# Chunk 1's key projection by linearity: the token mix left to TensorE

## What was changed

For chunk 1, `Wk @ (hh + tmk * dm)` is computed as `Wk @ hh + (Wk * tmk) @ dm`: VectorE's `mix(0, 1, 0)` is gone, GpSimd once scales the rows of `Wk` into `wk_mixed` (in the storage of a tile that is used much later), and TensorE does eight float32 matmuls into the same two banks where it did four. They stand between the two token-mean products, and two warm matmuls stand ahead of `wkv_out(0)` where there were nine. ScalarE copies chunk 1's keys out earlier in its order, and one of the two token means later. Counts of `mix_ready` are adapted (`MIXED`), and ScalarE's second normalisation, which overwrites `hn`, also waits for the key product.

```diff
-WARM_WKV = 9
+WARM_WKV = 2
+MIXED = 5 * 2
...
+        wk_mixed = x_q[:, :, :, :].rearrange("p c b t -> p (c b t)")[:, 0:2 * FB * D].bitcast(fp32)\
+            .rearrange("p (k n) -> p k n", k=FB)
...
+        def runs(ap):
+            return ap.rearrange("p (i t) -> p i t", t=TOK)
...
+            pool.wait_ge(dma["in_vecs"], 16)
+            pool.wait_ge(dma["in_wk"], 16)
+            for k in range(FB):
+                pool.tensor_scalar(wk_mixed[:, k, :], wk[:, k, :], tmk[:, k:k + 1], 0.0, ALU.mult, ALU.add)\
+                    .then_inc(wk_mixed_ready, 1)
             pool.wait_ge(floor_ready, 1)
...
                 if n == 1:
-                    act.wait_ge(mix_ready, 3 * FB * (c + 1))
+                    act.wait_ge(mix_ready, (3 * FB, MIXED)[c])
+                    act.wait_ge(k_done, c + 1)
...
             hmean_out(0)
-            hmean_out(1)
+            key_out(1)
             sigmoid_out(0, 0)
             centre_out()
-            key_out(1)
+            hmean_out(1)
...
             value_state(0)
-            mix(0, 1, 0)
             logsig(0, 0)
...
+                    pe.wait_ge(mix_ready, FB)
+                    project(wk, xk, KB, k_done, c)
                 else:
                     pe.wait_ge(ln_ready, 2 * CH)
-                pe.wait_ge(mix_ready, 3 * FB * c + FB)
-                project(wk, xk, KB, k_done, c)
+                    pe.wait_ge(hn_ready, FB * CH)
+                    for m in range(FB):
+                        for k in range(FB):
+                            pe.matmul(runs(bank(KB[1] + m)), wk[:, k, m * P:(m + 1) * P], before(hn, 1, k),
+                                      start=(k == 0), stop=False)
+                    pe.wait_ge(wk_mixed_ready, FB)
+                    pe.wait_ge(dm_ready, CH)
+                    for m in range(FB):
+                        for k in range(FB):
+                            last = pe.matmul(bank(KB[1] + m), wk_mixed[:, k, m * P:(m + 1) * P], dm[:, 1, k, :],
+                                             start=False, stop=(k == FB - 1))
+                    last.then_inc(k_done, 1)
...
-                warm(WARM_WKV, 6)
+                warm(WARM_WKV, 2)
...
             embed_mean(0)
+            key_head(1)
             embed_mean(1)
             warm_wkv()
-            key_head(1)
             wkv_out(0)
```

More of the change, by code:

```diff
@@ L182, in build @@
         wneg_ready, wseg_ready, floor_ready = sem("wneg_ready"), sem("wseg_ready"), sem("floor_ready")
+        wk_mixed_ready = sem("wk_mixed_ready")
         wo_sum_ready, wo_shift_ready = sem("wo_sum_ready"), sem("wo_shift_ready")
@@ L1185, in value_head @@
                     pe.wait_ge(hmean_ready, CH)
-                pe.wait_ge(mix_ready, 3 * FB * c + 2 * FB)
+                pe.wait_ge(mix_ready, (2 * FB, MIXED - FB)[c])
                 project(wv, xv, VB, v_done, c)
@@ L1194, in receptance_head @@
                     pe.wait_ge(v_ready, 1)
-                pe.wait_ge(mix_ready, 3 * FB * (c + 1))
+                pe.wait_ge(mix_ready, (3 * FB, MIXED)[c])
                 product(bank(RB[c] + m), wr, xr, m, c, FB).then_inc(r_done, 1)
@@ L1278, in receptance @@
                     pe.wait_ge(ln_ready, 3 * CH)
-                pe.wait_ge(mix_ready, 3 * FB * CH + 2 * FB * c + FB)
+                pe.wait_ge(mix_ready, MIXED + 2 * FB * c + FB)
                 project(wrec, xr, RECB, rec_done, c)
@@ L1285, in keys @@
                     pe.wait_ge(rneg_ready, CH)
-                pe.wait_ge(mix_ready, 3 * FB * CH + 2 * FB * (c + 1))
+                pe.wait_ge(mix_ready, MIXED + 2 * FB * (c + 1))
                 for m in range(m0, m1):
```

## The program it belongs to

```python
h  = layer_norm(x)                 # 16 images x 36 tokens x 256 channels
hh = time_shift(h)                 # token t-1, zero at t = 0
xk = h * tmk + hh * (1 - tmk)      # = hh + tmk * (h - hh)
xv = h * tmv + hh * (1 - tmv)
xr = h * tmr + hh * (1 - tmr)
k, v, sr = xk @ Wk.T, xv @ Wv.T, sigmoid(xr @ Wr.T)
x  = x + (sr * wkv(time_decay, time_first, k, v)) @ Wo.T
```

## Where the time went without the edit

| | before |
|---|---|
| time, median of 3 (range) | 147.65 us (147.55 to 148.34) |
| the profiled execution's own time | 147.78 us |
| its span | 145.5 us |
| mean granted TensorE clock | 0.965 of full speed |
| busy: PE / VectorE / ScalarE / GpSimd | 129.6 / 123.2 / 84.2 / 22.5 us |
| chain that ended last, by engine | PE 52%, DVE 29%, issue 7%, POOL 5%, ACT 5% |

### One profiled run, no edit

How to read it: one execution, slowest core, us unless ns; L and a number is a source line. 1 busy time by engine, 2 the same in 40 slices (tenths; PEclk the granted TensorE clock), 3 DMA queues, 4 the chain that set the end, 5 groups by cost and what they waited for, 6 DMA issues and landing times.

```text
span 145.5 us, 1987 instructions
## 1 busy us (share of the span) xinstructions
PE 129.6 (89%) x675; PEld 101.8 (70%) x675; DVE 123.2 (85%) x230; ACT 84.2 (58%) x165; POOL 22.5 (15%) x48
## 2 busy tenths in 40 slices
PE   6999989999698999999999998999999624849992
PEld 6787757787477777777777776787777423729671
DVE  0656997999999999689999959995759999799982
ACT  0635525977248859760677128956679918994000
POOL 3000000000100000000000000100059914938200
PEclk9999999999999999999999999999999995687999
DMA  5999994000000000000000000000000000000004
GB/s 144 340 387 426 418 416 165 0 0 2 0 0 2 0 0 5 0 0 0 0 0 0 5 0 0 0 0 7 0 0 0 0 0 0 0 5 0 0 0 162
DMA packets 4040, 9.03 MB, mean 62 GB/s; under 512 B 576, under 2 KB 2624, under 8 KB 3776
## 3 DMA queue, kind: packets, MB, share of 16 engines
q1 hardware_dynamic: 3024, 8.03, 14.3%
q10 hardware_dynamic: 1008, 0.90, 1.9%
HBM read 8.34 MB, written 0.59 MB: 61 GB/s over the span
## 4 chain that ended last, share of the span: by engine, by line
PE 52%; DVE 29%; issue 7%; POOL 5%; ACT 5%; DVEq 0%; POOLq 0%; ACTq 0%
PE ps L1119 16%; PE ps L1304 11%; PE ps L1145 5%; POOL front L326 4%; DVE arena L1043 4%; PE ps L1437 3%; PE ps L1227 3%; DVE bmax L668 2%; PE ps L1386 2%; PE ps L1382 2%; PE ps L1381 2%; DVE arena L1095 2%; DVE mx L1047 2%; PE ps L1445 1%; PE ps L1238 1%
## 5 line engine op out<-in xcount | busy, mean ns | idle before, releaser
L1227 PE MATMUL ps<-mean_w 128*128 128x128 f32 x96 | 17.3, 346 | 3.4 <-DVE mx L1075 2.0
L1227 PEld LDWEIGHTS ps<-mean_w 128*128 128x128 f32 x96 | 16.2, 255 | 4.4 <-DVE mx L1075 2.5
L1119 PE MATMUL ps<-xk,wkey 128*128 128x288 f32 x64 | 16.1, 407 | 0.0
L1304 PE MATMUL ps<-front,wval 128*128 128x288 f32 x64 | 16.0, 406 | 0.0
L1119 PEld LDWEIGHTS ps<-xk,wkey 128*128 128x128 f32 x64 | 12.1, 190 | 3.6 <-issue 0.4
L1304 PEld LDWEIGHTS ps<-front,wval 128*128 128x128 f32 x64 | 12.2, 190 | 3.4
L617 ACT ACTIVATE arena<-ps,wrow 128x288 f32<-128x288 f32 x24 | 11.4, 506 | 4.0 <-PE ps L1386 4.0
L1381 PE MATMUL ps<-x_hi,ffn_hi 128*128 128x288 f16 x48 | 12.7, 286 | 0.0
L1382 PE MATMUL ps<-x_hi,ffn_lo 128*128 128x288 f16 x48 | 12.7, 286 | 0.0
L515 ACT ACTIVATE front<-ps 128x288 f32<-128x288 f32 x16 | 6.6, 410 | 8.8 <-PE ps L1119 8.6
L1386 PE MATMUL ps<-x_lo,ffn_hi 128*128 128x288 f16 x48 | 9.8, 286 | 0.0
(11 more groups left out here) (183 smaller groups left out, 316.0 us busy)
## 6 DMA issues: line engine op xcount, KB each, us to landing
wkey<-wkey_dram SPq DMA_DIRECT2D x1, 1024.0 KB, 10.9
wval<-wval_dram SPq DMA_DIRECT2D x1, 1024.0 KB, 12.6
front<-patches_dram ACTq DMA_DIRECT2D x6, 144.0 KB, 4.9
front<-patches_dram SPq DMA_DIRECT2D x1, 864.0 KB, 6.8
front<-wtok_dram SPq DMA_DIRECT2D x6, 128.0 KB, 4.7
ffn_raw<-wgate_dram SPq DMA_DIRECT2D x1, 768.0 KB, 8.8
ffn_raw<-wup_dram SPq DMA_DIRECT2D x1, 768.0 KB, 14.0
ffn_raw<-wdown_dram SPq DMA_DIRECT2D x1, 768.0 KB, 15.4
```

The lines of the kernel that those rows point to most:

```text
L1119: last = pe.matmul(dst, w[:, k, m * P:(m + 1) * P], src[:, c, k, :], start=(k == 0), stop=(k == blocks - 1))
L1227: pe.matmul(ps[:, b, 0:P], mean_w[:, :], mean_w[:, :], start=True, stop=True)
L1304: last = pe.matmul(bank(VALB[c] + m), wval[:, k, m * P:(m + 1) * P], hidden[:, k, c * CT:(c + 1) * CT], start=(k == 0), stop=(k == HK - 1))
```

## Timing with the edit

The edit saved 0.63% of the run time.

| | before | after |
|---|---|---|
| time, median of 14 (range) | 147.88 us (146.94 to 148.81) | 146.86 us (146.03 to 147.54) |
| ratio, 95% interval | | 0.9937 (0.9916 to 0.9957) |
| profiled execution: own time / span | 147.78 / 145.5 us | 146.73 / 144.5 us |
| busy: PE / VectorE / ScalarE / GpSimd | 129.6 / 123.2 / 84.2 / 22.5 us | 128.3 / 122.5 / 84.1 / 23.6 us |

The kernel became faster: 1.02 us by the medians, 0.6 to 1.2 us by the interval of the ratio (0.0043 and 0.0084 of 147.88). Ratios leave out an execution that lies more than 1.5% above the fastest of its kernel, while medians and ranges keep it; there are two, one of the kernel before beside the experiments and one in experiment 3.

The account below looks back on a forecast made before the run. The prediction took VectorE to bound the kernel until 47 us, then TensorE to 86 us. Key mix to log-sigmoid, 0.84 us, less about 0.05 us, gave about 0.8 us: 147.65 - 0.8 = 146.85 us, range 146.4 to 147.6 us.

Parts of the forecast that it names:

- the path: Work that sets the end, forecast on VectorE until 47 us; starting log-sigmoid earlier there was to save about 0.8 us.
- its sum: Whole-kernel forecast: 147.65 us before, less 0.8 us from chunk 1's key mix, gives 146.85 us.
- The way to the other side: First eight half-passes twice as long from shifted reads: output product 0.9 us late, about 148.5 us; chance of slower 0.09.

Follow-up runs that it names:

- experiment 3: The changed kernel with nine warm matmuls instead of two ahead of chunk 0's output product: 147.93 us (median of 11), ratio to the kernel before 1.0012.

## Looking back

### Why the prediction was right

**The main cause.** The kernel is 0.63% faster (146.86 against 147.88 us) because VectorE, which sets the end from the value scan to about 47 us, no longer makes chunk 1's key mix between the value scan and log-sigmoid of chunk 0. Everything from log-sigmoid on moved up by 0.77 us: the output product of chunk 0 starts 5.26 us after the value scan where it was 6.03 us. With only the mix put back on VectorE, the kernel took 147.54 us (0.9996 of the kernel before, which took 147.65 us beside these runs) with the old 6.03 us; with only the mix taken out of the old kernel (the keys then lack the shifted tokens), it took 146.52 us (0.9912) with the new 5.26 us. The forecast let the path run on VectorE all the way to 47 us. That is too simple, though its sum does not use it: in the kernel before, TensorE sets the end up to 13 us, ScalarE from 26.4 to 29.8 us.

**The size.** The forecast took the distance of two starts, key mix to log-sigmoid, 0.84 us, not the mix's busy time of 0.92 us, and took 0.05 us off because ScalarE's negative part (the rectified negative receptance, an input of log-sigmoid) ends a little after VectorE is free. It measured 0.77 us; log-sigmoid started 0.03 us after that input's end, so ScalarE now sets its start. Starts were the right measure, since consecutive VectorE instructions overlap at their ends in these records: the mix's ended at 33.95 us, and log-sigmoid started at 33.87 us.

**The added matmuls.** The forecast had the first token mean, the 16 instructions of the split key product, the second mean and two warm matmuls (filler products of a constant with itself) end at about 36.7 us, just ahead of the output product's operand. In the trace they end at 36.38 us and TensorE waits 0.45 us more. The 12 instructions of a mean start from 26.07 to 28.98 us, 0.2425 us each, where the forecast had 0.25 us. The page "FP8 and Floating Point Precision" of the Trainium skill (section "TensorE Precision Notes") gives float32 four passes, and "TensorE: Matmul & The Clock Gate" (section "Wait — 56ns, not 53.3ns?") N / 2.4 GHz plus about 2.5 ns for a pass at full clock: an estimate of 4 x 122.5 = 490 ns for a 288-column matmul. The trace agrees within about 1%: two records of 0.2425 us, 485 ns.

**The place was needed.** The products fit only because warm matmuls made room: with nine in place of two ahead of the output product, and all else as changed, the output product started 0.95 us later, VectorE waited for its result, and the kernel took 147.93 us (ratio to the kernel before 1.0012). TensorE had about 0.6 us to spare. That the granted clock would stay without the seven warm matmuls was taken for granted, and it did: 1.00 from 20 to 104 us in both traces, the higher of its two levels.

**The way to the other side**, as forecast, was that reading the shifted tokens in eight runs of 36 would make those products slow. They are not: 2.10 us for eight records from the shifted view, 2.10 us from the plain tile.

**To the end.** The forecast let 0.8 us pass through a VectorE-bound and a TensorE-bound stretch undiminished. The channel mix's first product starts 0.76 us earlier by its distance from the scan (46.08 - 31.56 against 47.01 - 31.73), and both stretches are as full as before (8.96 of 9 us and 39.00 of 39 us). VectorE's last instruction starts 0.85 us earlier by that distance (110.25 against 111.10 us), and at the same 110.25 us with only the mix taken out of the old kernel. The other 0.17 us of the 1.0 us between the two spans lies ahead of the value scan (31.56 against 31.73 us), where no instruction of the path was changed.

**What was luck.** The forecast time, 146.85 us, met the median of 146.86 us almost exactly, but it was counted from 147.65 us, a median of three, and the kernel before then came out at 147.88 us (median of 14), and at 147.65 us (median of 23) in the later runs. So the change of 0.8 us was well forecast, and the hit to 0.01 us is chance. Whether the medians' 1.02 us holds more than the 0.77 to 0.85 us of the traces is open: the interval, 0.6 to 1.2 us, contains both, and against the later median it is 0.79 us.

### What to carry to other kernels

Where a vector engine sets the end and the matrix engine waits for it, an elementwise mix ahead of a matmul can be folded by linearity into two accumulated products, with the per-channel factor moved onto the weights once; the gain is the distance between starts on the bound engine, not the busy time. The added products are free only as long as they end before the next operand arrives: take that slack from starts, and pay with warm-up matmuls if it is short and the granted clock holds without them, as it did here. Test such a change both ways, the work put back alone and taken out alone, and compare distances from a shared instruction rather than spans.

### What the runs showed of the hardware

GpSimd's small addition to a chunk's first keys (128x16) took 0.22 or 0.23 us for chunk 0, where VectorE was idle, but 1.29 us for chunk 1 in the changed kernel with the mix put back (spans on GpSimd are rough in these profiles):

```profile
33.54 0.75 DVE L859 SCALAR_TENSOR_TENSOR arena<-xr,arena 128x576 f32<-128x576 f32 x1
33.75 1.29 POOL L332 TENSOR_TENSOR arena<-arena,floor 128x16 f32<-128x16 f32 x1 [11.47 <-ACT arena L455]
34.21 0.75 DVE L843 SCALAR_TENSOR_TENSOR arena<-arena 128x576 f32<-128x576 f32 x1
```

It began under one VectorE instruction with two tensor inputs and ended at 35.04 us, only after the next one (34.21 + 0.75 = 34.96 us). The Trainium skill, "SBUF — State Buffer" (section "Who interferes with whom"), says that a VectorE instruction with two SBUF inputs contends with a GpSimd instruction that reads SBUF. The trace agrees, and here the wait seems to span two instructions in a row. It was so in this one trace: in the other four the addition to chunk 1's keys took 0.37 to 0.54 us and ended about 0.1 us after the VectorE instruction under which it began. That contention is the cause is read from these times alone; no run tests it. It cost nothing, since the keys were wanted only at 38 us. GpSimd's row scaling itself, 11.41 to 12.35 us in the changed kernel, ran beside VectorE's evacuation from PSUM, which took 0.94 us for its two instructions as before.

The granted clock in the last stage differs between executions. It was 1.00 over the last products (134 to 143.8 us) of the kernel before and 0.91 in one execution of the changed kernel with the mix put back, where the first of these products start 0.24 us apart and not 0.12 us. That is the lower of the clock's two levels, until about 136 us. Over the last products that execution lost 1.01 us against the kernel before, as much as the whole change gained.
